# Four pairs of weight slots in place of six in the tile loop of a mixture of experts

### What is the reference?

```python
# E = 8 experts, D = 128, H = 512, 16384 tokens, top 2
xn = (xt - mu) * rsqrt(var + eps)
xe = xn[None] * ln_g[:, None, :] + ln_b[:, None, :]
h = gelu(einsum('end,edh->enh', xe, W1) + b1[:, None, :])
y = einsum('enh,ehd->end', h, W2) + b2[:, None, :]
out = (weights[:, :, None] * sel).sum(axis=1)     # sel: y of the two chosen experts
```

### What does the change do?

`SLOTS` becomes 4. The buffers, their semaphores, the number of the slot of a tile, the distance over which first experts are compared (`table` step 3) and the tiles loaded ahead of the loop (`SLOTS // 2`) all follow from it. The wait ahead of a tile's blocks is written with SLOTS: it was for the second layer of tile t - 6 and is now for that of tile t - 4.

```diff
@@ -76,7 +76,7 @@
 AHEAD = 2
 BACK = 2
 UNITS = 2 * RING
-SLOTS = 6
+SLOTS = 4
 BLOCK = 4 * H + D
@@ -465,13 +465,13 @@
                 load_row(place, (t + AHEAD) % RING, 1 if t + AHEAD >= RING else None)
                 if t >= SLOTS // 2:
                     if t >= SLOTS:
-                        sp.wait_ge(e_ready, 2 * t - 5)
+                        sp.wait_ge(e_ready, 2 * (t - SLOTS) + 7)
                     load_weights(a, b, changed, t % SLOTS)
             with sp.Fori(1, TILES // RING) as i:
                 for s in range(RING):
                     place, a, b, changed = load_step(i * RING + s)
                     load_row(place, (s + AHEAD) % RING, i + (s + AHEAD) // RING)
-                    sp.wait_ge(e_ready, i * UNITS + (2 * s - 5))
+                    sp.wait_ge(e_ready, i * UNITS + (2 * (s - SLOTS) + 7))
                     load_weights(a, b, changed, s % SLOTS)
```

### What did one profiled run look like?

One profiled execution on the slowest core, in us unless ns is written; L12 is line 12 of the kernel. 1 busy time (PEld: TensorE's weight loads), 2 busy tenths in 40 slices (PEclk: granted clock), 3 DMA queues, 4 the chain that ended last, 5 costly groups with the idle time before them and its releaser, 6 DMA issues.

```text
span 796.9 us, 27716 instructions
## 1 busy us (share of the span) xinstructions
PE 644.7 (81%) x9224; PEld 598.0 (75%) x9224; DVE 546.7 (69%) x1592; ACT 512.5 (64%) x1038; POOL 398.3 (50%) x524
## 2 busy tenths in 40 slices
PE   0179899457769530299999999999999999999996
PEld 0058778446632310299999999999999999999996
DVE  4816897168833560178788787887878788787875
ACT  2454867153311210288888888888888888888884
POOL 5000057778773725145555555555555655655653
PEclk9998999869975565599999999999999999999999
DMA  9891654744529409888878978798789989899960
GB/s 233 275 258 32 195 147 93 117 107 90 125 70 218 135 18 134 271 274 244 239 240 236 392 242 239 239 370 269 235 234 321 317 259 379 253 386 376 377 213 18
DMA packets 116503, 176.69 MB, mean 222 GB/s; under 512 B 27948, under 2 KB 83005, under 8 KB 115568
## 3 DMA queue, kind: packets, MB, share of 16 engines
q1 hardware_dynamic: 98448, 154.65, 61.9%
q0 software_dynamic: 16000, 20.61, 10.2%
q10 hardware_dynamic: 2016, 0.95, 1.1%
HBM read 206.52 MB, written 32.75 MB: 300 GB/s over the span
## 4 chain that ended last, share of the span: by engine, by line
PE 72%; DVE 9%; issue 5%; DMA 5%; ACT 4%; SPq 3%; ACTq 1%; POOL 0%; POOLq 0%; DVEq 0%
PE bank L948 9%; PE bank L950 9%; PE bank L949 9%; PE bank L965 9%; PE bank L963 9%; PE bank L964 9%; PE bank L801 3%; DMA pay_rows<-padding 2%; PE bank L935 2%; PE bank L959 2%; PE bank L856 2%; PE bank L883 2%; PE bank L882 2%; PE bank L844 2%; PE bank L867 1%
## 5 line engine op out<-in xcount | busy, mean ns | idle before, releaser
L593 POOL DMA_INDIRECT out<-pay x156 | 163.5, 1048 | 197.3 <-DVE pay L1350 140.3
L1355 DVE SCALAR_TENSOR_TENSOR pay<-pay 128x512 f16<-128x512 f32 x312 | 218.2, 700 | 52.4 <-ACT pay L755 52.4
L750 ACT ACTIVATE pay<-bank 128x512 f32<-128x512 f32 x312 | 186.3, 597 | 61.9 <-PE bank L950 60.7
L551 POOL DMA_INDIRECT pay_rows<-pay,slot x128 | 129.0, 1008 | 147.4 <-DVE slot L1182 109.3
L755 ACT ACTIVATE pay<-pay 128x512 f16<-128x512 f32 x312 | 193.9, 622 | 0.0
L948 PE MATMUL bank<-pay,stage 128*128 128x128 f16 x624 | 113.7, 221 | 0.9 <-DVE pay L1355 0.7
L949 PE MATMUL bank<-pay,stage 128*128 128x128 f16 x624 | 113.7, 221 | 0.0
L950 PE MATMUL bank<-pay,stage 128*128 128x128 f16 x624 | 113.7, 221 | 0.0
L965 PE MATMUL bank<-stage,pay 128*128 128x128 f16 x624 | 112.6, 219 | 0.0
L948 PE MATMUL bank<-pay 128*128 128x128 f16 x624 | 112.6, 219 | 0.0
L965 PE MATMUL bank<-pay 128*128 128x128 f16 x624 | 112.6, 219 | 0.0
(11 more groups left out here) (202 smaller groups left out, 1633.1 us busy)
## 6 DMA issues: line engine op xcount, KB each, us to landing
stage<-w_blocks SPq DMA_DIRECT2D x156, 544.0 KB
pay<-w_blocks SPq DMA_DIRECT2D x156, 544.0 KB
pay<-pay_rows SPq DMA_DIRECT2D x158, 66.5 KB, 4.0
pay<-in_x SPq DMA_DIRECT2D x3, 2048.0 KB, 12.9
w_blocks<-split_w SPq DMA_DIRECT2D x8, 512.0 KB
out<-pay POOLq DMA_INDIRECT x156, 4.0
stage<-in_L_ffn_W SPq DMA_DIRECT2D x1, 2048.0 KB
stage<-in_L_ffn_W SPq DMA_DIRECT2D x4, 512.0 KB
```

The costliest lines, as they stand in the source:

```text
L551: nc.gpsimd.indirect_dma_start(out=pay_dram, out_offset=bass.IndirectOffsetOnAxis(ap=slot[:, n:n + 1], axis=0), in_=pay[:, n, :], in_offse ...
L593: nc.gpsimd.indirect_dma_start(out=out_rows, out_offset=bass.IndirectOffsetOnAxis(ap=prow[s][:, TOKEN:TOKEN + 1].bitcast(I32), axis=0), in ...
L750: nc.scalar.activation(hid[v % 4], bank[2 + v % 4][:, :], ACT.Gelu, scale=1.0 / S4096).then_inc(gelu_ready, 1)
L1355: V.scalar_tensor_tensor(out=hl[v % 4], in0=hid[v % 4], scalar=S64, in1=hh[v % 4], op0=ALU.mult, op1=ALU.subtract).then_inc(split_ready, 1)
```

### How fast was the old version?

| | |
|---|---|
| Time, median of 3 (lowest to highest) | 797.83 us (797.13 to 799.2) |
| Profiled execution, its own time | 798.66 us |
| Its span | 796.9 us |
| Mean granted TensorE clock | 0.915 |
| TensorE busy | 644.7 us (81%) |
| VectorE busy | 546.7 us (69%) |
| ScalarE busy | 512.5 us (64%) |
| DMA queue q1 (hardware), MB and share of 16 engines | 154.65, 61.9% |
| DMA queue q0 (software), MB and share | 20.61, 10.2% |

### Faster or slower?

The kernel now needs 5.8% more time.

The changed kernel took 844.28 us (median of 4 runs, 839.97 to 846.69) against 797.89 us (797.13 to 799.2) for the kernel before on the same chip: a ratio of 1.0581, with a 95% interval of 1.0555 to 1.0606. It is slower by 46.4 us, and inside the range of 822 to 918.

What follows compares the result with a forecast made beforehand. The prediction took TensorE to bound the tile loop. It added 79 us for late blocks (31 us in single-block tiles, about 48 us in two-block tiles) to 797.8, giving 877, shaded down to 870 us, range 822 to 918.

Steps and rivals of the forecast that it cites:

- TensorE bounds the loop, and nothing waits for a block in the kernel before: Tile loop before the change: TensorE busy all of every 20 us from 480 us on; blocks asked for 8.7 us ahead.
- A landing of 4.2 us: Estimated time for a 544 KB block to land: 1.0 us over a 66 KB row's least 3.0 us, plus some queueing.
- Requests that leave 0.4 us (first block) and 0.7 us (second) behind the matmuls that free the slots: Issue delay of block requests behind the end of the matmuls freeing the pair, estimated from the spacing of the issues.
- Tiles that load one block, about 125 at 0.25 us, 31 us: Loop tiles loading one block: 0.7 + 4.2 - 4.35 = 0.55 us late, half recurring, 0.25 us each, 31 us.
- Tiles that load both, 28 at 1.7 us, 48 us: Tiles at seven changes of first expert, four slots each: 0.4 + 4.2 - 2.9 = 1.7 us late, about 48 us.
- The reloads that are saved free nothing: About two first blocks fewer per switch, 14 in all, 7.6 MB; frees nothing in a stage where TensorE never waits.

### Why the prediction held, and which of its sizes were off

**The main cause.** A block of weights takes longer to land than the changed kernel gives it. Blocks are asked for when the tile four places back is done, in place of six: the lead falls from 8.7 to 2.9 us for the first block of a tile and from about 10 to 4.35 us for the second, of which 0.70 us go to the issue. 3.65 us are left, a second block that is alone in the queue is there after about 3.8 to 4.0 us, and TensorE stands still. The run that shows it keeps all six slot pairs and only makes the request late: 854.9 us, as slow as the changed kernel's 844.3 and more. With six pairs and one tile more of lead it is 803.7 us, near the 797.4 of the kernel before. The slots themselves, the fewer reloads and the row requests behind the wait are not the cause; rows asked for a tile earlier took GpSimd's wait for them from 183 to 20 us and left the ratio to the kernel before at 1.058.

**TensorE bounds the loop, and nothing waits for a block in the kernel before: right.** Two stretches of its loop show TensorE busy all of 20 us at the full clock, with no wait. So every stall that the change makes adds to the time, and 24.0 us ahead of first units, 24.0 us ahead of second units and 3.3 us at a low clock are the 51.3 us by which the profiled loop grew.

**A landing of 4.2 us, from a small transfer's least time, part of the time that a block's bytes take at the rate of a busy stretch, and some queueing: near.** The chain of the changed kernel shows 3.9 to 4.6 us for most and up to 5.6 us where two blocks share the engines. The Trainium skill fits a DMA issued by GpSimd with 2.0 us plus its bytes at 436 GB/s ("DMA: Bandwidth & Descriptors", section "Anatomy of one DMA — SWDGE (gpsimd) path"); an estimate by it is 3.28 us for 557,056 bytes. By that estimate no lone second block would be late (0.70 + 3.28 is under 4.35), and some 80 late second units in tiles that load one block speak against it for these requests of SyncE under load.

**Requests that leave 0.4 us (first block) and 0.7 us (second) behind the matmuls that free the slots: right where one block is loaded.** Measured are 0.44 and 0.70 us in the median. Where both are loaded the second leaves at 0.95 us, which the prediction left out.

**Tiles that load one block, about 125 at 0.25 us, 31 us: the mechanism right, the size too high.** (Half of the 0.55 us of lateness would be 0.275 and 34 us.) Measured are 18.3 us in 115 such tiles, 0.16 us each, and 22.7 us for all 156 tiles in a kernel that never reloads first blocks (820.0 us). The lateness is 0.3 us rather than 0.55, and the halving, by which a stall in one tile spares the next one, was right.

**Tiles that load both, 28 at 1.7 us, 48 us: this step failed.** They cost 32.7 us, 1.17 each. The 1.7 us were charged to every tile in full, while the prediction itself halved the stall of the other tiles. The same halving holds here: the request for the next tile is issued before TensorE stalls for this one, so requests follow by 2.98, 4.92, 3.03 and 4.29 us in turn. The size of one lateness was right: 14 of the 28 tiles stall by 1.1 to 2.5 us, 1.68 on average. What failed is that the other 14 pay almost nothing. Half of 48 is 24 us, which is what the stalls ahead of first units sum to. The rest of the 32.7 the prediction had at nothing: 21 late second units in these tiles, 4.7 us, with 4.98 to 7.67 us from request to start, and some 3.3 us of low clock. The forecast of 870 us was 26 too high against 844.3, about as much by the single-block tiles (31 us for 18.3) as by these (48 for 32.7).

**The reloads that are saved free nothing: true while nothing is late, but they have a price once blocks are.** With six pairs and the same late request, 40 tiles reload the first block in place of 28, and the kernel takes 10.6 us more. (The prediction's 7.6 MB of saved reloads are 14 blocks of 0.557 MB, 7.8 MB.)

**What isn't separated.** Asking for the first block one unit earlier gave 828.2 us, 16 of 46 us back, where a loss from its lateness alone would have given 22 to 28. How much of what is left at the changes of the first expert is bandwidth, and how much the second block's place behind the first in the queue, no run told apart. With five tiles of lead only those places still cost, 6.3 us in all at 803.7 us, by single landings of 5.9 to 6.7 us; a stretch of the same kernel, most of it with two blocks a tile and the DMA engines at a share of 1.02 and 387 GB/s, had hardly a stall (360 matmuls in 20 us of 362).

### What carries over to other kernels?

The number of buffers is worth its lead in time, and what counts is when the request can go out, not how many buffers lie filled: compare the units of work between request and use, less the time to issue, with the landing measured in the same traffic, and add a reserve for stretches in which more than one transfer is under way for each item. Here 3.65 us (4.35 less 0.70) against a landing of 3.8 to 4.0 cost 3% (820.0 against 797.4 us, in the kernel that reloads second blocks only), and about 6.5 us (7.25 less 0.70) left none of these blocks late. A stall of one tile is lead for the next when the next request has gone out already, so in a loop of this order a lateness of L costs about L/2 a tile. The Trainium skill advises to issue a DMA early and wait on its semaphore late ("DMA: Bandwidth & Descriptors", section "Rules for kernel authors"). The 797, 804 and 855 us that six, five and four tiles of lead gave with the same slots agree.

### What did the runs show of the hardware?

Where one wait of SyncE stands ahead of both requests, the second leaves 0.70 us behind the matmuls that free it, in the median; with the first request moved ahead it leaves at 0.33 us. This alone brought the kernel from 346 to 359 matmuls in a 20 us stretch with one block a tile. Where the first block is loaded too, the second request leaves 0.95 us behind the matmuls in the changed kernel.

Two stalls of the changed kernel let the clock fall. Behind the idle of 2.38 us that ended at 549.29 us the granted clock was about half, 1.2 GHz in place of 2.4, and TensorE started 26 matmuls in 3 us, where it starts 53 or 54:

```profile
547.00:549.00 2.00, 0.00 (x0) 0.00 (x0) 1.53 (x5) 0.22 (x1) 0.84 (x1) 1.00 1.05 326
549.00:552.00 3.00, 2.71 (x26) 2.75 (x27) 0.00 (x0) 1.24 (x3) 0.69 (x2) 0.52 0.96 374
```

```profile
549.29 0.27 PE L948 MATMUL bank<-pay,stage 128*128 128x128 f16 x1 [2.38 <-DMA stage<-w_blocks]
```

This cost some 1.7 us each time. Not every stall of this length did it: with six slots and the late request an idle of 2.52 us, ended at 467.28 us, left the granted clock at 1.00:

```profile
467.00:470.00 3.00, 2.72 (x48) 2.68 (x49) 0.61 (x1) 1.77 (x4) 0.51 (x2) 1.00 0.95 370
```
